# VectorE adds a head's six chunks in one strided instruction, and the first context is split in the query part

## What was changed

- VectorE's part of a head's sum: three additions, the first of them early, become one reduce_sum over a view of the probabilities with the six chunks innermost, a step of 224 floats (896 bytes). In group 1 VectorE takes two heads in place of one, and GpSimd two in place of three. One early maximum goes ahead of a unit's last head.
- GpSimd splits all four quarters of every later context; before VectorE took the fourth.
- The first context is split in prepare: ScalarE copies the high parts after the queries of the batch before the last, GpSimd and VectorE take two quarters each. For that ctx_hi and ctx_lo are allocated outside, and the stack of keys is two tensors, of which the later lies where prepare's tiles were; its rows of ones are set in attend.
- In prepare the low parts of the key and value weights move from VectorE to GpSimd.
- The waits for the stored queries and the stored item move from the end of prepare into attend, ahead of the loads and writes that need them.

```diff
...
@@ -197,16 +197,17 @@
-        wraw = sb("wraw", [P, 3, KC, D])
+        qst_hi, qst_lo = sb("qst_hi", [P, 2, G, SQ], F32R), sb("qst_lo", [P, 2, G, SQ], F32R)
+        w_T = sb("w_T0", [P, KC, P])
+        wraw_kv, wraw_q = sb("wraw_kv", [P, 2, KC, D]), sb("wraw_q", [P, KC, D])
         wq_hi, wq_lo = sb("wq_hi", [P, KC, D], F32R), sb("wq_lo", [P, KC, D], F32R)
         bq_sb = sb("bq_sb", [P, G])
         xt, xn = sb("xt", [QT, X_SLOTS, 2, D]), sb("xn", [QT, 2, 2, D])
         st, mv = sb("st", [QT, 2, 6]), sb("mv", [QT, 2, 2])
         std, rstd = sb("std", [QT, 2]), sb("rstd", [QT, 2])
...
@@ -263,10 +262,6 @@
                         sp.dma_start(q_s[hl, b, groups[0] * P:groups[1] * P].rearrange(
                             "(g p) q -> p g q", p=P), t[:, b % 2, groups[0]:groups[1]].bitcast(F32)
                                      ).then_inc(q_stored[b % 2], 16)
-            sp.wait_ge(item_stored, 16)
-            sp.wait_ge(first_ctx_loaded, 16)
-            sp.wait_ge(q_stored[0], 32 * (B // 2))
-            sp.wait_ge(q_stored[1], 32 * (B // 2 - 1) + 32 * G)
 
         @block.gpsimd
         def _(pool):
...
@@ -274,13 +269,28 @@
             pool.wait_ge(eps_ready, 1)
             make_identity(pool, identity, identity_ready)
             pool.wait_ge(identity_ready, 2)
-            for g in range(G):
+            for g in range(G // 2):
                 for h in range(HG):
                     wait(pool, stack_ready, g * HG + h)
-                    pool.memset(kstack[96:STACK, g, h, :].bitcast(F32), 1.0).then_inc(stack_ready, 1)
-            pool.wait_ge(stack_ready, G * HG)
+                    pool.memset(early_kstack[96:STACK, g, h, :].bitcast(F32), 1.0).then_inc(stack_ready, 1)
+            pool.wait_ge(stack_ready, G // 2 * HG)
+
+            def weights_lo(n):
+                k, c = divmod(n, KC)
+                pool.wait_ge(w_hi_ready, n + 1)
+                nc.gpsimd.tensor_tensor((wk_lo, wv_lo)[k][:, c, :], wraw_kv[:, k, c],
+                                        (wk_hi, wv_hi)[k][:, c, :].bitcast(F32), ALU.subtract)
+
+            for n in range(KC + 2):
+                weights_lo(n)
             quant.ratios(pool, 0, 0, wt[:, :], 512)
+            for n in range(KC + 2, 2 * KC):
+                weights_lo(n)
             quant.values(pool, 0, 0, wt[:, :], 512)
+            for c in (0, 2):
+                pool.wait_ge(ctx_hi_ready, c + 1)
+                nc.gpsimd.tensor_tensor(ctx_lo[:, c, :], ctx_raw[:, c, :], ctx_hi[:, c, :].bitcast(F32),
+                                        ALU.subtract).then_inc(ctx_lo_ready, 1)
 
         @block.scalar
         def _(act):
...
@@ -333,6 +343,11 @@
                     weights_hi(b)
                 if b == 3:
                     quant.magnitudes(act, 0, wt[:, :], 512)
+                if b == B - 2:
+                    act.wait_ge(first_ctx_loaded, 16)
+                    for c in range(KC):
+                        nc.scalar.activation(ctx_hi[:, c, :], ctx_raw[:, c, :], ACT.Copy
+                                             ).then_inc(ctx_hi_ready, 1)
 
         @block.vector
         def _(dve):
...
@@ -365,17 +380,10 @@
                         t_banks[t][:, 0:KC * QT].rearrange("p (c q) -> p c q", c=KC),
                         xT_hi[:, b % 2, :, s].bitcast(F32), ALU.subtract).then_inc(xT_lo_ready, 1)
 
-            def weights_lo(b):
-                for n in (2 * b, 2 * b + 1):
-                    k, c = divmod(n, KC)
-                    dve.wait_ge(w_hi_ready, n + 1)
-                    nc.vector.tensor_tensor((wk_lo, wv_lo)[k][:, c, :], wraw[:, k + 1, c],
-                                            (wk_hi, wv_hi)[k][:, c, :].bitcast(F32), ALU.subtract)
-
             norm(0)
             for c in range(KC):
                 dve.wait_ge(wq_hi_ready, c + 1)
-                nc.vector.tensor_tensor(wq_lo[:, c], wraw[:, 0, c], wq_hi[:, c].bitcast(F32),
+                nc.vector.tensor_tensor(wq_lo[:, c], wraw_q[:, c], wq_hi[:, c].bitcast(F32),
                                         ALU.subtract).then_inc(wq_lo_ready, 1)
             x_lo(0)
             norm(1)
...
@@ -391,13 +399,15 @@
                         out=qst_lo[:, b % 2, g, :], in0=q_banks[g][:, 0:SQ], scalar=bq_sb[:, g:g + 1],
                         in1=qst_hi[:, b % 2, g, :].bitcast(F32), op0=ALU.add, op1=ALU.subtract
                     ).then_inc(q_lo_ready, 1)
-                if b < 4:
-                    weights_lo(b)
                 if b == 2:
                     dve.wait_ge(item_loaded, 16)
                     quant.scales(dve, 0, 0, wt[:, :], 512)
                 if b == 4:
                     quant.codes(dve, 0, wt[:, :], 512)
+            for c in (1, 3):
+                dve.wait_ge(ctx_hi_ready, c + 1)
+                nc.vector.tensor_tensor(ctx_lo[:, c, :], ctx_raw[:, c, :], ctx_hi[:, c, :].bitcast(F32),
+                                        ALU.subtract).then_inc(ctx_lo_dve, 2)
 
         @block.tensor
         def _(pe):
...
@@ -508,7 +519,7 @@
         def sem(name):
             return ctx.enter_context(nc.semaphore(name))
 
-        ctx_hi, ctx_lo = sb("ctx_hi", [P, KC, SK], F32R), sb("ctx_lo", [P, KC, SK], F32R)
+        late_kstack = sb("late_kstack", [STACK, G // 2, HG, SK], F32R)
 
         kT_hi, kT_lo = sb("kT_hi", [P, 2, SK], F32R), sb("kT_lo", [P, 2, SK], F32R)
         bk_sb = sb("bk_sb", [P, G])
...
@@ -559,12 +568,15 @@
         HALF = NCH // 2
         PAIRS = HG * HALF
 
-        POOL_HEADS, DVE_HEADS = (HG, 3, 3, 3), (0, 1, 1, 1)
+        POOL_HEADS, DVE_HEADS = (HG, 2, 3, 3), (0, 2, 1, 1)
         K_DMAS, Q_DMAS, M_DMAS = 3 * HG, 3, 2
         AHEAD = 3
         FIRST_PIECES = 2 * AHEAD
         plans = {(g, last): unit_plan(g, last) for g in range(G) for last in (False, True)}
 
+        def kstack(g):
+            return (early_kstack, late_kstack)[g // 2][:, g % 2]
+
         def side(g, n, last):
 
             before = sum(len(plans[i, last][1]) + 1 for i in range(g))
...
@@ -588,7 +600,7 @@
 
         def ctx_lo_count(b, c):
 
-            return b * (KC - 1) + (c + 1) - 1
+            return b * KC + (c + 1) - 2
 
         def dve_sums_count(b, g, h):
...
@@ -680,6 +691,8 @@
                              ).then_inc(att_stored[g % 2], 16)
 
             load_items(0)
+            sp.wait_ge(q_stored[0], 32 * (B // 2))
+            sp.wait_ge(q_stored[1], 32 * (B // 2 - 1) + 32 * G)
             for V in range(AHEAD):
                 load_q(0, V)
             for V in range(AHEAD):
...
@@ -700,8 +713,9 @@
                      for g in range(G)]
                 if not last:
 
-                    sp.wait_ge(ctx_lo_ready, snap(ctx_lo_count(b, KC - 2)))
-                    sp.wait_ge(ctx_lo_dve, snap(b * 2 + 4))
+                    sp.wait_ge(ctx_lo_ready, snap(ctx_lo_count(b, KC - 1)))
+                    if isinstance(b, int) and b == 0:
+                        sp.wait_ge(ctx_lo_dve, 4)
                     sp.dma_start(ctx_raw[:, :, :], ctx_v[bass.ds(next_b, 1)].rearrange(
                         "b p c s -> p (b c) s")).then_inc(ctx_loaded, 16)
                 for g in range(G):
...
@@ -777,7 +792,14 @@
                                         half_sum[:, h, SQ:2 * SQ], ALU.add).then_inc(sums_ready, 1)
 
             pool.wait_ge(const_ready, 4)
-            split_ctx(0)
+            pool.wait_ge(q_stored[0], 32 * (B // 2))
+            pool.wait_ge(q_stored[1], 32 * (B // 2 - 1) + 32 * G)
+            pool.wait_ge(item_stored, 16)
+            for g in range(G // 2):
+                for h in range(HG):
+                    wait(pool, ones_ready, g * HG + h)
+                    pool.memset(late_kstack[96:STACK, g, h, :].bitcast(F32), 1.0).then_inc(ones_ready, 1)
+            pool.wait_ge(ones_ready, G // 2 * HG)
 
             def batch(b, last):
                 quant.ratios(pool, b * W_BATCH, 0, wt[:, 0, :], 512)
...
@@ -896,22 +917,6 @@
 
         @block.vector
         def _(dve):
-            def split_first_ctx():
-
-                for c in (1, 3):
-                    dve.wait_ge(ctx_hi_ready, c + 1)
-                    nc.vector.tensor_tensor(ctx_lo[:, c, :], ctx_raw[:, c, :],
-                                            ctx_hi[:, c, :].bitcast(F32), ALU.subtract
-                                            ).then_inc(ctx_lo_dve, 2)
-
-            def split_ctx_end(b):
-
-                c = KC - 1
-                dve.wait_ge(ctx_hi_ready, b * KC + (c + 1))
-                nc.vector.tensor_tensor(ctx_lo[:, c, :], ctx_raw[:, c, :],
-                                        ctx_hi[:, c, :].bitcast(F32), ALU.subtract
-                                        ).then_inc(ctx_lo_dve, 2)
-
             def maximum(V, h, t):
                 if h == 0 and t == 0:
...
@@ -924,23 +929,12 @@
                 for n in tiles:
                     maximum(V, *divmod(n, 2))
 
-            def head_sums(b, g, h, part):
-
-                n = 2 * (b * sum(DVE_HEADS) + (sum(DVE_HEADS[:g + 1]) - HG + h))
```

(103 more changed lines are left out.)

## The computation

```python
def reference(x, ctx_1024, wq, bq, wk, bk, wv, bv, wo, bo, w_gate, w_up, w_down):
    # x: (8, 224, 512), ctx_1024: (8, 750, 512); 16 heads of 32
    xn = layernorm(x)
    q, k, v = proj(xn, wq, bq), proj(ctx_1024, wk, bk), proj(ctx_1024, wv, bv)   # (8, 16, S, 32)
    probs = softmax(einsum("bhqd,bhkd->bhqk", q, k) / sqrt(32))
    x = x + concat_heads(einsum("bhqk,bhkd->bhqd", probs, v)) @ wo.T + bo
    xn = layernorm(x)
    h = silu(fp4_linear(xn, w_gate)) * fp4_linear(xn, w_up)
    return x + fp4_linear(h, w_down)

def fp4_linear(x, w):      # both quantised and dequantised in blocks of 16
    return fp4_quant_dequant(x) @ fp4_quant_dequant(w).T
```

## The kernel as it stood

| what | value |
|---|---|
| time, median of 3 runs | 1131.69 us (1131.43 to 1133.52) |
| the profiled execution: its own time, its span | 1133.28 us, 1131.5 us |
| busy over the span: TensorE, its weight loads, VectorE, ScalarE, GpSimd | 1045.3, 874.3, 799.3, 515.9, 550.6 us |
| mean granted clock of TensorE | 0.973 |
| last product of the queries begins, first product of the keys begins | 69.34 us, 76.42 us |
| in the query part: eight weight splits on VectorE, mean of one | 5.1 us, 682 ns |
| in the attention: a context split on GpSimd, on VectorE, mean | 2064 ns, 949 ns |
| attention, TensorE idle before the sums' products for VectorE, for GpSimd | 6.1 us, 5.0 us |

### One profiled run, no edit

How to read it: one execution, slowest core, us unless ns; L and a number is a source line. 1 busy time by engine, 2 the same in 40 slices (tenths; PEclk the granted TensorE clock), 3 DMA queues, 4 the chain that set the end, 5 groups by cost and what they waited for, 6 DMA issues and landing times. The chain is left out here.

```text
span 1131.5 us, 21124 instructions
## 1 busy us (share of the span) xinstructions
PE 1045.3 (92%) x7004; PEld 874.3 (77%) x7004; DVE 799.3 (71%) x1215; ACT 515.9 (46%) x964; POOL 550.6 (49%) x452
## 2 busy tenths in 40 slices
PE   5977999999999999999999998387999999999996
PEld 5876888778778787787787866276888888888885
DVE  6946688677787886877878865588666666666643
ACT  3432554654645546546455445544333333333321
POOL 4010765864756658647566567244333333333311
PEclk9988999999999999999999997599999999999998
DMA  8666265364453652634536336610212122111000
GB/s 275 194 181 148 74 180 150 81 168 112 128 159 101 175 152 76 170 112 126 162 100 175 100 96 208 218 56 29 66 57 68 64 65 73 56 56 56 28 19 28
DMA packets 93213, 128.48 MB, mean 114 GB/s; under 512 B 13680, under 2 KB 52976, under 8 KB 93168
## 3 DMA queue, kind: packets, MB, share of 16 engines
q1 hardware_dynamic: 93168, 127.90, 39.2%
HBM read 63.53 MB, written 27.23 MB: 80 GB/s over the span
## 5 line engine op out<-in xcount | busy, mean ns | idle before, releaser
L920 DVE TENSOR_REDUCE mx<-max_banks 112x1 f32<-112x752 f32 x256 | 231.3, 933 | 77.4 <-PE max_banks L1027 77.0
L858 ACT ACTIVATE probs<-score_bank 125x448 f32<-125x448 f32 x384 | 202.9, 541 | 95.9 <-PE score_bank L1048 92.2
L1027 PE MATMUL max_banks<-kstack,qstack 96*112 96x376 f32 x512 | 137.5, 360 | 20.4 <-DVE mx L920 10.8
L1048 PE MATMUL score_bank<-qstack,kstack 98*125 98x224 f32 x768 | 152.3, 287 | 3.0 <-DMA qstack<-mrow 1.4
L1048 PEld LDWEIGHTS score_bank<-qstack,kstack 98*125 98x125 f32 x768 | 131.9, 191 | 22.5 <-ACT probs L858 7.0
L95 PE MATMUL gu_banks<-w_hi,yT_hi 128*128 128x512 f32 (+1 forms) x336 | 126.2, 376 | 2.5 <-DVE raw_buf L1525 2.5
L97 PE MATMUL gu_banks<-w_hi,yT_lo 128*128 128x512 f32 (+1 forms) x336 | 124.7, 371 | 0.0
L769 POOL TENSOR_TENSOR half_sum<-probs 125x448 f32<-125x448 f32 x72 | 83.7, 1162 | 77.3 <-ACT probs L858 77.3
L1027 PEld LDWEIGHTS max_banks<-kstack,qstack 96*112 96x112 f32 x512 | 77.8, 180 | 51.9 <-DVE mx L920 24.4
L147 POOL TENSOR_TENSOR code_h<-raw_buf,ninv_h 128x1408 f32<-128x1408 f32 x14 | 37.8, 2698 | 127.2 <-DVE ninv_h L139 127.2
L95 PE MATMUL side_bank<-ctx_hi,early_w 128*128 128x376 f32 (+1 forms) x256 | 88.4, 345 | 6.9 <-POOL ctx_lo L754 6.8
(11 more groups left out here) (135 smaller groups left out, 2396.7 us busy)
## 6 DMA issues: line engine op xcount, KB each, us to landing
kstack<-kT_hi SPq DMA_DIRECT2D x256, 93.8 KB, 2.2
raw_buf<-ctxT SPq DMA_DIRECT2D x8, 1500.0 KB, 7.0
kstack<-kT_lo SPq DMA_DIRECT2D x128, 93.8 KB, 2.2
qstack<-q_s SPq DMA_DIRECT2D x96, 112.0 KB, 2.3
w_s<-w_T SPq DMA_DIRECT2D x33, 256.0 KB, 2.2
wt<-w_items SPq DMA_DIRECT2D x8, 1024.0 KB, 5.6
early_w<-w_s SPq DMA_DIRECT2D x4, 1024.0 KB, 7.8
late_lo<-w_s SPq DMA_DIRECT2D x5, 768.0 KB, 7.2
```

Of the source, the lines that this page charges most:

```text
L858: nc.scalar.activation(probs[:, h, 2 * cp * SQ:2 * (cp + 1) * SQ], score_banks[(HALF * h + cp) % 2][0:CH, 0:2 * SQ], ACT.Exp, scale=SCORE_ ...
L920: nc.vector.reduce_max(mx[:, 2 * h + t:2 * h + t + 1], max_banks[0:QT, t, :, 0:KH], AX.XY).then_inc(max_ready, 1)
L1027: last = nc.tensor.matmul(max_banks[0:QT, t, s, 0:KH], qstack[0:96, g, h, t * QT:(t + 1) * QT], kstack[0:96, g, h, k0:k0 + KH], start=True ...
L1048: last = nc.tensor.matmul(score_banks[(HALF * h + cp) % 2][0:CH, k * SQ:(k + 1) * SQ], kstack[0:STACK, g, h, c * CH:(c + 1) * CH], qstack[ ...
```

## Forecast, written ahead of the run

TensorE was taken as busy for 567 of 590 us in the attention. From 1131.7 us, 5.5 us for the seam and query part and 3 us in the attention were subtracted: 1123 us, range 1113 to 1136.

## Measured

Run time went up by 1.2%.

| | before | after |
|---|---|---|
| time, median | 1132.45 us (1131.43 to 1133.52) | 1146.01 us (1143.22 to 1148.87) |
| the profiled execution: its own time, its span | 1133.28, 1131.5 us | 1147.79, 1146.0 us |
| first products of the sums begin | 135.49 us | 129.34 us |
| last products of the sums begin | 706.62 us | 720.91 us |

The changed kernel is slower by 1.2%: ratio 1.012, 95% interval 1.0088 to 1.0151. The last two rows are two marks in the profiled execution, and they share the loss out. The products of half_sum with ones occur once in each of the 32 units. The first of them comes 135.49 - 129.34 = 6.2 us earlier than before. From the first to the last it was 571.1 us and is now 591.6 us, 20.4 us more. The rest of the kernel takes the same time within 0.2 us (1131.5 - 706.6 = 424.9 us, 1146.0 - 720.9 = 425.1 us).

What follows compares the result with a forecast made beforehand.

Steps and rivals of the forecast that it cites:

- The price of the reduction: Attention, VectorE: 1344 elements take about 1.7 us at the maxima's rate; 67 us of additions become 54 us of reductions.
- little of the reduction would reach TensorE: Attention, after the last probabilities: the whole 1.7 us replaces two shorter additions behind one maximum; TensorE has 23 idle us.
- The way to the other side: Attention: 896-byte step doubles element cost, reduction 3.3 us, 24 unit ends hold TensorE 1.2 us each, 1155 us; slower 0.22.
- The start: Seam between query part and attention, plus the query part: together 5.5 us saved.
- query term: Query part: GpSimd takes eight weight splits from VectorE; 1 us saved at most, TensorE idle only 2.3 us there.
- seam term: Between query part and attention: TensorE starts at about 73 against 76.4, 3.5 us saved, 1 to 2 more if clock holds.
- GpSimd's fourth quarter of the context: Attention: GpSimd's fourth context split ends just when the fourth quarter of the keys needs it.
- A gain in the attention: Attention: 3 us saved, counted with the reductions and GpSimd's fourth context split.

## Review

### Why the prediction of a gain was wrong

The main cause of the slowdown is the step of 896 bytes at which VectorE's new reduction reads the probabilities. With it one reduction of 1344 elements takes 2503 ns; with the same 1344 elements read as neighbours it takes 1546 ns, and the kernel takes 1118.8 us in place of 1146.0 us. Only the order of reading differed between the two (and so which elements are summed).

- **The price of the reduction failed.** The prediction took the rate of the maxima, 752 elements in 0.933 us, and made 1.7 us of 1344. Those maxima read neighbours in PSUM, and the new reduction reads SBUF at a step of 896 bytes. At unit step the rate was fair (1.55 us measured against 1.7); at the real step the instruction was half as long again as forecast. The three additions that it replaced took 2.78 us in all, so VectorE gave back only 0.28 us a head, and took eight heads more: 67 us of additions became 80 us of reductions, where 54 were forecast.
- **Where it falls made it cost.** Of the three additions the first came early; after the last probabilities only 0.94 + 0.78 us were left. The reduction can't start before the last probabilities are there. TensorE covers about 2.6 us of it with the products with the values. A maximum and 1.5 us fit nearly into that, a maximum and 2.5 us don't: the sums' products waited 26.5 us for VectorE, against 1.0 us before the change and 0.2 us with the unit step. The prediction said that little of the reduction would reach TensorE behind one maximum; at 1.5 us that held, at 2.5 us it did not.
- **The second head of group 1 made it worse.** Its reduction of 2.6 us was still running when the last probabilities came, so the next one started later, and TensorE waited 1.6 to 2.1 us there, against 0.8 us in most other units; these eight waits are 14.8 of the 26.5 us. From sums to sums, a unit of group 1 grew from 15.4 to 17.1 us. With that head given back to GpSimd they took 16.0 to 16.1 us and the whole kernel 1132.9 us, no different from before.
- **Four of those waits cost the clock as well, in the profiled execution.** The granted clock was 0.53 from 304 to 307 us, after 302 to 304 us, in which TensorE had been busy for 0.73 of 2 us. There were four such dips between 130 and 600 us, none in the kernel before, and none with one head in group 1; each of the units of group 2 behind them took 16.6 to 16.8 us in place of 15.6. By these units that is an estimated 4 us of the 13 us between the changed kernel and the one with that head given back, and it was in no term of the prediction. Three other units with a wait of 1.8 us in group 1 had no dip, and the other three executions of the changed kernel had a mean granted clock of 0.967 to 0.973, against 0.964 in this one, so the share differs from one to the next.
- **The way to the other side was the right mechanism with a wrong size.** The prediction named a doubled cost per element at this step, 3.3 us a reduction and 1155 us. The runs showed 2.5 us and 1146 us. Its 1.2 us of waiting a unit matches the mean of 26.5 us over 23 waits only by luck, as that mean is made of waits of 0.8 us and of the long ones that the second head of group 1 causes. It had been given too small a chance: no row showed a strided read on VectorE, and the sum was built on rows of another kind of read. The Trainium skill, Advanced Engine Details and Errata, section Memory Cachelines, says that SBUF has lines of 16 bytes and that at least two accesses have to hit a line for full speed. The runs agree: two elements to a line (step 8 bytes) took 1547 ns, one to a line took 2629 ns at 16 bytes, 2602 at 32 and 2503 at 896. The Trainium skill, SBUF — State Buffer, section Door 1: The DMA port swizzle, gives "4 fp32" as how far one can stride for free; if that is read as a step of four elements, here it cost 2629 ns against 1547, and the measurement decides.
- **The start came out in sum, but not in its steps.** Forecast were 5.5 us: TensorE's start on the keys 3.5 us earlier, some more if the clock stays up, and 1 us at most from the query part, where GpSimd takes over the weight splits. The first products of the sums came 6.2 us earlier. But the queries' last product began 4.0 us earlier (65.36 us against 69.34), the pause before the keys was only 2.6 us shorter (4.19 us against 6.80), and the clock gave nothing: the keys' products ran at the slow 0.52 us from 69.8 to 75.5 us, before from 76.4 to 81.1 us. That a query term too small and a seam term too large gave nearly the right sum is luck. What makes the query part 4.0 us shorter was not taken apart; from 40 to 60 us TensorE's idle time fell from 2.3 to 0.9 us. With VectorE's additions put back the whole kernel took 1128.4 us, 0.38% less than before (interval 0.22% to 0.54%), so the start is a gain that stays.
- **GpSimd's fourth quarter of the context was too small a worry.** The prediction looked at the keys that need it. What seems to suffer, if GpSimd has three heads in group 1, are its sums: with the additions put back the sums' products waited 8.6 us for GpSimd, against 1.6 us before, mostly in group 1 behind the splits. No run moved the fourth split alone. In the changed kernel this doesn't show: there GpSimd has only two heads in group 1, and the products wait for VectorE.
- **A gain in the attention was there, at unit step, and larger than counted.** With the reduction at unit step the attention from first to last sums took 561.2 us, 10 us less than before, where the prediction had 3. That run adds up the wrong elements; a kernel whose probabilities lie so that the right ones are neighbours was not run. One thing that the prediction did not count: GpSimd's own additions got shorter when VectorE reduced in place of adding. Its last addition of a head took 666 ns on average with one strided reduction a group, and 754 ns with the three additions back.

In sum: 6.2 us gained up to the first sums, 20.4 us lost in the attention, and 0.2 us elsewhere make 14.5 us in the profiled executions. The 20.4 us are 30.4 us that the step costs (591.6 against 561.2 us), less the 10.0 us that the same instruction gives without it. Those 30.4 us fit the two costs read above: 26.3 us more of waiting and an estimated 4 us of clock.

### What to carry to other kernels

When an instruction is priced by another's rate, compare how the two walk through memory, not only engine and count: in this reduction on VectorE, fp32 elements in SBUF 16, 32 or 896 bytes apart took 1.6 to 1.7 times as long as neighbours, those 8 bytes apart no longer. Fusing several short instructions into a long one that can start only when the last input is there moves work onto the path, and is worth it only if the long one fits under what the next engine does meanwhile. Before giving an engine a second such piece, add up what it still has to do between the last input and the moment when its result is wanted.

### What the runs showed of the hardware

- A reduction over 1344 fp32 elements of 125 partitions took 1546 ns with neighbours, 1547 ns at a step of 8 bytes, 2629 ns at 16, 2602 ns at 32 and 2503 ns at 896 bytes. So the penalty has a threshold between 8 and 16 bytes and is hardly larger further out; what makes 896 bytes slightly cheaper than 16 was not tried.
- A wait of TensorE of about 2 us (1.8 to 2.1) was followed by some 3 us at or near the level of 1.2 GHz (a granted clock of 0.53 from 304 to 307 us) in four places of the execution, while three other units with a wait of 1.8 us kept their clock. What sets the two apart stays open.
- GpSimd's split of a quarter of the context took 2064 ns on average before, when VectorE split the fourth quarter beside it (the longest took 2.68 us, half of them 1.81 us or less), and 1804 ns in the changed kernel (the longest 1.83 us), where VectorE has only maxima there.
